# A four-layer network in one launch: the layer norm's shift and scale moved into ScalarE's copy, signals cleared inside stages, and the layer 2 scan and layer 1 experts reordered

**Profile.** One profiled execution on the slowest core, in us unless ns is written; L12 is line 12 of the kernel. 1 busy time (PEld: TensorE's weight loads), 2 busy tenths in 40 slices (PEclk: granted clock), 3 DMA queues, 4 the chain that ended last, 5 costly groups with the idle time before them and its releaser, 6 DMA issues. The chain is left out here.

```text
span 955.3 us, 10173 instructions; the slowest of 8 cores (948.2 to 955.3 us)
## 1 busy us (share of the span) xinstructions
PE 573.8 (60%) x2670; PEld 307.5 (32%) x2670; DVE 671.5 (70%) x1983; ACT 423.9 (44%) x1070; POOL 290.4 (30%) x289
## 2 busy tenths in 40 slices
PE   4499569648446577988888967688961000000475
PEld 2367543227424122322333323435641000000264
DVE  4721446360375899999998894586757999999655
ACT  3244147504224334544545542265634666666112
POOL 1000000021000998978988770110004222210100
PEclk9789869859865699999999998677875555555565
DMA  9400230000003998889886660000000000000100
GB/s 277 140 1 1 82 94 1 1 0 2 1 1 99 220 220 186 175 166 194 174 175 157 143 112 1 0 1 1 1 1 1 1 0 1 1 1 1 44 1 11
DMA packets 27218, 64.21 MB, mean 67 GB/s; under 512 B 3724, under 2 KB 6680, under 8 KB 27032
## 3 DMA queue, kind: packets, MB, share of 16 engines
q1 hardware_dynamic: 27160, 63.56, 29.2%
HBM read 62.37 MB, written 0.79 MB: 66 GB/s over the span
## 5 line engine op out<-in xcount | busy, mean ns | idle before, releaser
L1467 POOL TENSOR_TENSOR L_W<-l2a_in_row,l2a_uT 128x512 f32<-128x512 f32 x128 | 160.8, 1284 | 53.6 <-DMA l2a_in_row<-l2a_row_store 53.6
L1693 DVE TENSOR_TENSOR_SCAN L_W<-psum,L_W 128x1024 f32<-128x1024 f32 (+1 forms) x84 | 147.2, 1773 | 15.2 <-ACT psum L1423 13.8
L1329 PE MATMUL psum<-l2a_products,ident 128*128 128x512 f32 x256 | 130.8, 637 | 0.0
L2195 ACT ACTIVATE l3a_ring<-l3a_pre 128x32 f32<-128x32 f32 x512 | 106.0, 232 | 49.1 <-DVE l3a_pre L2244 48.6
L1423 ACT ACTIVATE psum<-l2a_deltaT,side_by_side 128x511 f32<-128x511 f32 x128 | 83.9, 683 | 96.6 <-DVE L_W L1693 96.5
L2244 DVE TENSOR_TENSOR_SCAN l3a_pre<-psum,l3a_ring 128x64 f32<-128x64 f32 x512 | 121.1, 278 | 4.7 <-POOL l3a_ring L2205 0.8
L2181 PE MATMUL psum<-turned,l3a_xr 128*128 128x128 f32 x8 | 2.1, 441 | 157.3 <-DVE l3a_xr L2256 157.3
L1479 POOL TENSOR_TENSOR l2a_products<-L_W,l2a_out_row 128x512 f32<-128x512 f32 x52 | 66.1, 1272 | 43.5 <-DVE L_W L1693 42.9
L2205 POOL TENSOR_TENSOR l3a_ring<-l3a_x_in,side_by_side 128x256 f32<-128x256 f32 x64 | 39.2, 625 | 89.4 <-DVE l3a_pre L2244 78.3
L1329 PEld LDWEIGHTS psum<-l2a_products,ident 128*128 128x128 f32 x256 | 50.6, 203 | 48.3 <-issue 43.2
L1024 POOL CAST l1b_ones<-ones 128x128 bf16<-128x128 f32 x1 | 0.3, 289 | 186.3 <-SPq L934 186.3
(11 more groups left out here) (549 smaller groups left out, 1204.2 us busy)
## 6 DMA issues: line engine op xcount, KB each, us to landing
l2a_in_row<-l2a_row_store SPq DMA_DIRECT2D x64, 512.0 KB, 6.0
l2a_out_row<-l2a_row_store SPq DMA_DIRECT2D x52, 256.0 KB, 6.2
side_by_side<-in_side_by_side_dram SPq DMA_DIRECT2D x1, 2321.0 KB
L_W<-in_L_ffn_W_dram SPq DMA_DIRECT2D x1, 2048.0 KB
L_W<-in_L_ffn_wi_dram SPq DMA_DIRECT2D x1, 2048.0 KB, 8.9
l0a_wmod<-in_L_wmod_dram SPq DMA_DIRECT2D x4, 384.0 KB, 7.9
l3b_mask<-_ffn_attention_mask_dram SPq DMA_DIRECT2D x1, 1024.0 KB, 6.5
turned<-in_turned_dram SPq DMA_DIRECT2D x1, 512.0 KB, 6.6
```

The lines of the kernel that those rows point to most:

```text
L1329: ins = nc.tensor.matmul(total[:, :], m.ident[:, :], products[:, p % SUMMED, i, :], start=(p == 0 and i == 0), stop=(p == PAIRS - 1 and i ...
L1467: nc.gpsimd.tensor_tensor(inputs[:, n % INPUTS, :], in_row[:, p % LOADS_IN, n % 2, :], uT[:, :], ALU.mult)\
L1693: nc.vector.tensor_tensor_scan(state[p % STATES][:, rows, :].rearrange(both), decay[:, rows, :].rearrange(both), inputs[:, at + rows.start ...
L2195: nc.scalar.activation(ring[:, (t + 1) % RING, own, 0], pre[:, own, 1], ACT.Tanh).then_inc(step_done[c], 1)
```

**Starting point.**

| what | value |
|---|---|
| time, median of 3 | 960.1 us (959.1 to 961.19) |
| profiled execution, its own time | 957.04 us |
| its span, slowest core (all cores) | 955.3 us (948.2 to 955.3) |
| busy: PE, DVE, ACT, POOL | 60%, 70%, 44%, 30% |
| mean granted TensorE clock of the cores | 0.764 to 0.783 |
| layer 1, second half: first norm operation to last addition | 191.71 to 250.67 us |
| of it, turning of the combine tables: eight groups of four transposes, 1.09 us for two groups at the end | 219.35 to 225.90 us |
| layer 2 mixer, turning of keys and queries | 290.50 to 310.28 us |
| layer 2 mixer, DMA issue: grouped rows (12), then rows for the scan | from 295.90, from 303.33 us |
| layer 2 mixer, last matmul of the sum over pairs | 580.23 us |

**Computes.**

```python
h = _layernorm(x) * (1 + ca) + sa          # ca, sa: one row of 128 per sequence, half and layer
x = x + ga * half_layer(h, weights)
# layer 1, second half: eight experts, two chosen per token, 64 places each
expert_in = jnp.einsum('gth,gtec->gech', xg, dispatch)
h = jax.nn.gelu(jnp.einsum('gech,ehf->gecf', expert_in, wi))
out = jnp.einsum('gech,gtec->gth', jnp.einsum('gecf,efh->gech', h, wo), combine)
# layer 2 mixer: attention of 16 heads beside a state-space scan of N = 128 states
h = exp(dt * A) * h + dt * bt * xt ;  y = sum(h * ct)
```

**Change tried.** The joined edits are five. (1) In four half layers (both of layer 1, the second of layers 0 and 2) VectorE only normalises; TensorE makes columns of the shift and scale rows with two one-column matmuls, and ScalarE's copy of the turned rows applies them. Layer 1's second half also needs `h` itself modulated, which VectorE does after the turn. (2) The two clearing blocks go; GpSimd clears the signals of past stages inside layer 1's and layer 2's second halves. (3) In layer 1's second half the two sums over tables are interleaved, GpSimd makes combine tables only after all four `sent` tables, and their transposes come between experts, copied by VectorE. (4) In the layer 2 mixer only the keys are turned first; queries are turned inside the first pairs, the first two pairs carry no attention, the four first row loads are issued ahead of the grouped rows, and each group has its own signal. (5) Eight multiplications by the q and k norms become two.

```diff
+def dve_norm_alone(dve, nc, m, L):
+    for j in range(NT):
+        nc.vector.tensor_scalar(m.h[:, j, :], m.X[:, j, :], m.mean[:, j:j + 1], m.rstd[:, j:j + 1], ALU.subtract, ALU.mult)\
+            .then_inc(L.h_ready, 1)
+    dve.drain()
+
+def dve_modulate(dve, nc, m, L):
+    dve.wait_ge(L.hT_made, 1)
+    scale, shift = (mod_row(m, L.layer, 3 * L.half + k) for k in (1, 0))
+    nc.vector.tensor_tensor(m.h[:, :, :], m.h[:, :, :], scale, ALU.mult)
+    dve.drain()
+    nc.vector.tensor_tensor(m.h[:, :, :], m.h[:, :, :], shift, ALU.add)
+    dve.drain()
+
+def pe_transpose_norm(pe, nc, m, L, bank, columns):
+    for k in range(2):
+        ins = nc.tensor.matmul(columns[:, k:k + 1], m.mod[:, L.layer, 3 * L.half + k, :], m.ident[:, 0:1], start=True, stop=True)
+    ins.then_inc(L.columns_made, 1)
+    for j in range(NT):
+        pe.wait_ge(L.h_ready, j + 1)
+        ins = nc.tensor.transpose(bank[:, j * P:(j + 1) * P], m.h[:, j, :], m.ident[:, :])
+    ins.then_inc(L.hT_made, 1)
+
+def act_modulate_hT(act, nc, m, L, bank, columns):
+    act.wait_ge(L.columns_made, 1)
+    nc.scalar.activation(m.shift_scale[:, :], columns[:, 0:2], ACT.Copy)
+    act.drain()
+    act.wait_ge(L.hT_made, 1)
+    nc.scalar.activation(m.hT[:, :], bank[:, :], ACT.Identity, scale=m.shift_scale[:, 1:2], bias=m.shift_scale[:, 0:1])\
+        .then_inc(L.hT_ready, 1)
...
-def clear_signals(nc, m):
...
+def pool_clear_signals(pool, m):
+    for sem in m.past_counters:
+        pool.sem_clear(sem)
...
 (layer 1, second half)
-                for half in range(2):
-                    for j in range(NT):
-                        pe.wait_ge(sent_ready, j + 1)
+                for j in range(NT):
+                    pe.wait_ge(sent_ready, j + 1)
+                    for half in range(2):
                         ins = nc.tensor.matmul(bank[half][:, :], m.h[:, j, :], sent[:, j, 4 * half:4 * half + 4, :],
...
+                    if e == 0:
+                        pe.wait_ge(rows_ready, 2)
+                    if e < 2 * NT:
+                        turn_table(e)
...
+                pool_clear_signals(pool, m)
                 pool.wait_ge(probs_ready, 1)
-                for j in range(NT):
-                    pool.wait_ge(sent_ready, j + 1)
+                pool.wait_ge(sent_ready, NT)
+                for j in range(NT):
...
 (layer 2 mixer)
+    FIRST = 2
...
-        n = 1 + p % 2 if t < TILES else 2
+        n = 0 if p < FIRST else 1 + p % 2 if t < TILES else 2
...
+    def turned_in(p):
+        begin = 0 if p == 0 else KV + 2 * (p - 1)
+        return range(min(KV + begin, QK), min(KV + (KV if p == 0 else begin + 2), QK))
...
+                for i in range(KV):
+                    turn(i)
+                pe.wait_ge(keys_copied, KV)
...
+                    if 2 * p % GROUP == 0:
+                        pe.wait_ge(rows_grouped[2 * p // GROUP], 16 * PARTS)
...
+                def copy_queries(p):
+                    for i in turned_in(p):
+                        act.wait_ge(parts_turned, i + 1)
+                        nc.scalar.activation(q_turned[0:USED, i - KV, :], query_bank[i % 2][0:USED, :], ACT.Copy)\
+                            .then_inc(query_copied, 1)
...
-                sp.wait_ge(rows_split, 1)
-                for g in range(N // GROUP):
...
                 sp.wait_ge(rows_stored, 32)
                 for i in range(PAIRS + ROWS_OUT):
...
+                    if i == LOADS_IN - 1:
+                        sp.wait_ge(rows_split, 1)
+                        for g in range(N // GROUP):
+                            for k in range(PARTS):
+                                sp.dma_start(grouped[k * GROUP:(k + 1) * GROUP, g, :], parts[g * GROUP:(g + 1) * GROUP, k, :])\
+                                    .then_inc(rows_grouped[g], 16)
...
-            if i in (4, 6):
-                clear_signals(nc, m)
+            if i in (3, 5):
+                m.past_counters, m.counters = m.counters, []
```

More of the change, by code:

```diff
@@ L73, in allocate @@
     m.hT = sb("hT", [P, T])
+    m.shift_scale = sb("shift_scale", [P, 2])
     m.stored = ctx.enter_context(nc.semaphore("stored"))
@@ L189, in __init__ @@
         self.hT_made = self.counter("hT_made")
+        self.columns_made = self.counter("columns_made")
         self.hT_ready = self.counter("hT_ready")
@@ L545, in _ @@
                 pe.wait_ge(m.ffn0_loaded, m.ffn0_count)
-                pe_transpose_h(pe, nc, m, L, bank[7])
+                pe_transpose_norm(pe, nc, m, L, bank[7], bank[0])
                 pe.wait_ge(L.hT_ready, 1)
@@ L605, in _ @@
                 dve.wait_ge(m.ffn0_loaded, m.ffn0_count)
-                dve_norm(dve, nc, m, L)
+                dve_norm_alone(dve, nc, m, L)
                 dve.wait_ge(logits_made, 1)
@@ L802, in _ @@
                 act_statistics(act, nc, m, L)
-                act_copy_hT(act, nc, m, L, bank[7])
+                act_modulate_hT(act, nc, m, L, bank[7], bank[0])
                 act.wait_ge(qkv_made, 2)
@@ L958, in _, with turn_table @@
                 ins.then_inc(counted, 1)
-                for half in range(2):
-                    for j in range(NT):
-                        pe.wait_ge(sent_ready, j + 1)
+                for j in range(NT):
+                    pe.wait_ge(sent_ready, j + 1)
+                    for half in range(2):
                         ins = nc.tensor.matmul(bank[half][:, :], m.h[:, j, :], sent[:, j, 4 * half:4 * half + 4, :],
                                                start=(j == 0), stop=(j == NT - 1))
-                    ins.then_inc(rows_made, 1)
-                for j in range(NT):
[L966 to L976, removed]
+                        if j == NT - 1:
+                            ins.then_inc(rows_made, 1)
+                def turn_table(k):
+                    pe.wait_ge(comb_ready, k // 2 + 1)
+                    if k >= 2:
+                        pe.wait_ge(combT_ready, k - 1)
+                    for e in range(4):
+                        ins = nc.tensor.transpose(bank[k % 2][:, e * P:(e + 1) * P], comb[:, k // 2 % 2, 4 * (k % 2) + e, :],
+                                                  m.ident[:, :])
+                    ins.then_inc(comb_turned, 1)
                 for e in range(E + 1):
                     if e < E:
+                        if e % 4 == 0:
+                            pe.wait_ge(rows_ready, e // 4 + 1)
                         if e >= 2:
@@ L1036, in _ @@
                 dve_statistics(dve, nc, m, L)
-                dve_norm(dve, nc, m, L)
+                dve_norm_alone(dve, nc, m, L)
+                dve_modulate(dve, nc, m, L)
                 dve.wait_ge(logits_made, 1)
@@ L1097, in _ @@
                                             bc(place[:, j, :].unsqueeze(2), [P, E, P]), ALU.is_equal).then_inc(sent_ready, 1)
-                for e in range(E):
-                    dve.wait_ge(expert_made, e + 1)
-                    nc.vector.tensor_copy(results[:, e, :], bank[4 + e % 2][:, 0:P]).then_inc(expert_ready, 1)
+                for e in range(E + 1):
+                    if e >= 1:
+                        dve.wait_ge(expert_made, e)
+                        nc.vector.tensor_copy(results[:, e - 1, :], bank[4 + (e - 1) % 2][:, 0:P]).then_inc(expert_ready, 1)
+                    if e < 2 * NT:
+                        dve.wait_ge(comb_turned, e + 1)
+                        nc.vector.tensor_copy(combT[:, e // 2, 4 * (e % 2):4 * (e % 2) + 4, :], bank[e % 2][:, :])\
+                            .then_inc(combT_ready, 1)
                 dve.wait_ge(out_made, 1)
@@ L1129, in layer2_mixer @@
     assert t >= ITERATIONS
-    busy = len([step for step in steps if step and step[0] < TILES])
+    busy = 1 + max(p for p, step in enumerate(steps) if step and step[0] < TILES)
+    def turned_in(p):
+        begin = 0 if p == 0 else KV + 2 * (p - 1)
+        return range(min(KV + begin, QK), min(KV + (KV if p == 0 else begin + 2), QK))
     SHARED = [p for p in range(PAIRS) if p < busy or p % 5 in (1, 3)]
@@ L1148, in layer2_mixer @@
         split_ready, parts_turned = L.counter("split_ready"), L.counter("parts_turned")
-        part_copied = [L.counter(f"part_copied{i}") for i in range(2)]
+        keys_copied, query_copied = L.counter("keys_copied"), L.counter("query_copied")
         in_made, sel_ready, sel_used = L.counter("in_made"), L.counter("sel_ready"), L.counter("sel_used")
@@ L1153, in layer2_mixer @@
         abs_ready, log_ready = L.counter("abs_ready"), L.counter("log_ready")
-        scan_inputs, rows_split, rows_grouped = L.counter("scan_inputs"), L.counter("rows_split"), L.counter("rows_grouped")
+        scan_inputs, rows_split = L.counter("scan_inputs"), L.counter("rows_split")
+        rows_grouped = [L.counter(f"rows_grouped{g}") for g in range(N // GROUP)]
         scores_made, top_ready, shifted_made, exps_ready = (L.counter(n) for n in
@@ L1210, in layer2_mixer @@
         value_bank = [m.bank[6 - g % 2] for g in range(KV)]
```

(51 more changed lines are left out.)

6 lines of the change are left out of this document (1 added, 5 removed).

**Outcome.** Faster: a run takes 2.5% less time than it did.

The changed kernel takes 935.66 us against 959.67 us for the kernel before, run beside each other: ratio 0.9747, 95% interval 0.9730 to 0.9764, 24.0 us less. The prediction was 932.5 us. In the profiled executions (957.04 us before, 935.7 us after) the span of the slowest core went from 955.3 to 933.7 us, and the mean granted clock of the cores stayed where it was (0.764 to 0.783 before, 0.767 to 0.789 after).

What follows compares the result with a forecast made beforehand. No single engine was taken to bound the kernel, but chains of engines waiting at seams and heads. 7 + 5 + 5.5 + 10 = 27.5 us off 960.1 gave 932.5 us, 8 times in 10 between 925 and 941.

Steps and rivals of the forecast that it cites:

- the mixer: Layer 2 mixer: first scan starts near 302.5 instead of 314.01, 11.5 us; about 1.5 us return, leaving 10 us.
- The heads of four half layers: Modulation without VectorE's multiply and add: some 1.8 us go in each of four half layers, 7 us.
- The experts: Layer 1's second half: experts start near 217 instead of 225.74; transposes sit between experts, about 5 of 9 us remain.
- Holding GpSimd back: Layer 1's second half: a GpSimd that waits should bring the four one-hot tables from 8.03 to about 5.3 us.
- The clearing seams: Two seams where signals are cleared: VectorE stands 3.20 us there, 0.37 us at another; 5.5 us saved.
- The way to slower: Late grouped rows, two pairs without attention (7.5 us) and transposes between experts outweigh savings: 963 us; chance of slower 0.02.

**Why the prediction was right, and where it was not.**

The kernel became 24.0 us faster (959.67 to 935.66 us, ratio 0.9747) where 27.5 us were forecast. The time before is a sum of chains without slack at the heads and seams of stages, and four separate cuts into those chains make the difference. By the times of the stages, with one part put back at a time, they are worth 8.6 to 10.9 us for the modulation, 7.8 us for the order of the experts, 4.4 to 5.5 us for the clearing and 2.4 to 3.9 us for the mixer of layer 2. As whole times the same four kernels were 9.8, 5.6, 7.2 and 4.9 us slower than the changed one, each known to about 3 us. The largest single cause by both is the modulation, though by the whole times its lead is no larger than their uncertainty: without VectorE's multiply and add ahead of the turn, four stages are each 1.7 to 3.0 us shorter. The step that failed is the mixer, forecast at 10 us.

- **The heads of four half layers, forecast 1.8 us each and 7 us together.** The head itself came out as forecast: from the first normalising operation to turned rows it took 4.32 us before and 2.47 us after, 1.85 us less. What a stage gains by it was not the same everywhere, because TensorE's granted clock rises from the lower to the upper of its two levels (1.2 and 2.4 GHz) soon behind the head, and the new head meets the earlier rise more often. In the second 8 us of layer 0's second half the granted clock was 0.78 to 0.87 of the upper level on all 48 cores of the kernels with the new head, but with the old one 0.79 to 0.81 on 5 of 16 cores and 0.60 to 0.65 on 11. Against the five the new head gains about 1.1 us in that stage, against the eleven 2.3 to 3.3 us. What decides which rise a core gets stays open. ScalarE's scaled copy takes 0.78 us where the plain one takes 0.60 us. The Trainium skill, "ScalarE: Activation LUTs", section "What ACT_TABLE_LOAD costs", says that each per-partition operand adds about 93 ns to such an operation; with two of them the trace's 0.18 us agrees.
- **The experts, forecast 5 us.** The direction and the mechanism held, the size was too small by 2.6 to 2.8 us. The experts start 9.95 us after the first one-hot table, where about 11.8 us were forecast and 20.56 us stood before; and the eight groups of transposes between the experts cost 2.9 us, not 4. Holding GpSimd back was named as part of the gain and is none: with GpSimd beside VectorE again the tables took 8.03 us instead of 4.63 us, and the kernel was no slower (930.56 us beside 956.35 us for the kernel before, ratio 0.9729), since TensorE's 8.8 us over the tables set the end.
- **The clearing seams, forecast 5.5 us.** VectorE's wait at the seam went from 3.20 us to 0.38 us, and with the two blocks back the two stages are 4.4 to 5.5 us longer on cores of the same clock. GpSimd's clears, made when it had nothing to do, are hidden.
- **The mixer, forecast 10 us: an 11.5 us earlier scan of which 1.5 us return.** The earlier scan came (60.0 us from the stage's start to the first scan before, 48.4 us after), but 8 to 9 us returned, and the stage is 2.5 us shorter in the two profiled runs, 2.4 to 3.9 us by the old mixer put back. The term that was mis-sized is what returns. Up to the third of its 64 pairs of states, 3.2 us are given back: 0.9 us at the first pair, which waits for grouped rows that now load late, and 2.3 us at the two pairs without attention. These take 10.2 us, more than two pairs with attention (7.9 us before), because the next pair's first score stands behind a sum that waits for a row load, and VectorE behind the score. With attention from the first pair and nothing else changed, the ratio to the kernel before was 0.9695, 5.0 us less, and the stage took 344.4 us instead of 348.9 us. The second part, 2.9 us in the median, is in two of four pairs in which VectorE does a run of small operations while GpSimd multiplies: a 16-element operation took up to 3.91 us there, 5.64 us on a core of the kernel with attention from the first pair, and 0.20 us without GpSimd. This part was seen in the traces and not tested by a run of its own; what sets how the two engines meet stays open, and so does the rest, 2 to 3 us.
- **The way to slower, given 963 us**, named the late grouped rows and the two pairs without attention. Both are there, with 0.9 us and 4.5 to 5 us, and were simply far from cancelling the rest.

That the total came close is luck in part, since two errors went opposite ways: the mixer brought 6 to 8 us less than its term, the modulation and the experts together 4 to 7 us more than theirs. The four parts put back add up to 23 to 28 us by stage times, so they account for the 24.0 us, but no closer than that.

**What to carry to other kernels.**

At the head of a dependent stage, an affine step that the next engine's copy can apply at 0.18 us more can be worth more than its own rows say, when the matmuls behind it then meet an earlier rise of the clock; how much depends on the core. When a long loop is started sooner, price what its first rounds wait for in program order (a score behind a sum behind a load) rather than the length of one round, and try the loop without special first rounds. A gain in one engine's rows (tables in 4.63 instead of 8.03 us) counts only if that engine's product is what the next one is waiting for. Before a put-back is read from medians, look whether the cores of a run fall into groups: a part's price can differ by a microsecond between them.

**What the runs showed of the hardware that was not expected.**

A VectorE operation of 128 x 16 elements took 5.64 us: it began during the first of five GpSimd multiplies of about 1.25 us each that ran one after another, and ended 0.04 us after the last; elsewhere in the same kernel it took 0.20 us. The four one-hot tables of VectorE took 4.63 us alone and 8.03 us beside GpSimd. The Trainium skill, "SBUF — State Buffer", section "Who interferes with whom", states that the two engines share a pair of ports that one holds for a whole instruction while the other blocks; the traces agree (in the kernel before, core 3, VectorE's third table started at 207.46 beside a GpSimd instruction that ended at 209.29, and ended at 210.38, 1.09 us after it, where a table alone takes 1.22 us), and they show besides that VectorE can stay blocked across several GpSimd instructions in a row.
